# One preamble stage for a two-sort edge ordering: interleaved sorts, in-tile rank on TensorE, sorted edges placed by a one-hot product

**Profile.** How to read it: one execution, slowest core, us unless ns; L and a number is a source line. 1 busy time by engine, 2 the same in 40 slices (tenths; PEclk the granted TensorE clock), 3 DMA queues, 4 the chain that set the end, 5 groups by cost and what they waited for, 6 DMA issues and landing times. The chain is left out here.

```text
span 1923.7 us, 26809 instructions
## 1 busy us (share of the span) xinstructions
PE 1398.3 (73%) x7772; PEld 1175.5 (61%) x7772; DVE 1235.7 (64%) x3477; ACT 937.7 (49%) x1778; POOL 1107.5 (58%) x1132
## 2 busy tenths in 40 slices
PE   6780429999996899999489999654333309999833
PEld 3470128888885788888368888543222208888822
DVE  8670626666663777776289999374444319999865
ACT  2220204444442676776266666266565544444376
POOL 5776676767753577876433232267777753344236
PEclk9755759999998799999789999756566659999955
DMA  2000135666654567774545554587777543333212
GB/s 56 1 2 2 2 104 190 221 220 219 222 194 175 207 238 248 256 253 174 214 152 205 193 195 170 155 286 264 261 258 261 197 144 94 87 87 88 60 55 113
DMA packets 110519, 313.79 MB, mean 163 GB/s; under 512 B 46178, under 2 KB 47666, under 8 KB 110404
## 3 DMA queue, kind: packets, MB, share of 16 engines
q0 software_dynamic: 64000, 184.08, 29.2%
q1 hardware_dynamic: 46404, 128.34, 19.0%
HBM read 161.28 MB, written 156.47 MB: 165 GB/s over the span
## 5 line engine op out<-in xcount | busy, mean ns | idle before, releaser
L885 PE MATMUL ps_b<-yhi,whi 128*128 128x500 f32 x960 | 390.5, 407 | 8.6 <-DVE ylo L752 8.6
L885 PE MATMUL ps_b<-yhi,wlo 128*128 128x500 f32 x960 | 375.5, 391 | 0.0
L885 PE MATMUL ps_b<-ylo,whi 128*128 128x500 f32 x960 | 374.8, 390 | 0.0
L829 ACT COPY aggT<-ps_b 128x500 f32<-128x500 f32 x240 | 137.9, 574 | 348.0 <-PE ps_b L885 348.0
L781 DVE BATCH_NORM_STATS2 stat<-aggT 128x6 f32<-128x500 f32 x240 | 163.2, 680 | 200.9 <-ACT aggT L829 200.7
L669 POOL DMA_INDIRECT rows<-rows_out,node_at x160 | 189.1, 1182 | 130.7 <-ACT rows_out L834 93.9
L885 PEld LDWEIGHTS ps_b<-yhi,whi 128*128 128x128 f32 x960 | 182.8, 190 | 40.1 <-DVE ylo L752 9.1
L1102 PE MATMUL fin_ps_x<-ident,fin_X 128*127 128x128 f32 (+1 forms) x320 | 77.0, 407 | 179.2 <-DVE fin_xr L1034 165.5
L885 PEld LDWEIGHTS ps_b<-yhi,wlo 128*128 128x128 f32 x960 | 181.4, 189 | 37.8
L885 PEld LDWEIGHTS ps_b<-ylo,whi 128*128 128x128 f32 x960 | 182.5, 190 | 30.8
L1102 PEld LDWEIGHTS fin_ps_x<-ident,fin_X 128*127 128x127 f32 (+1 forms) x320 | 65.6, 295 | 195.5 <-DVE fin_xr L1034 173.1
(11 more groups left out here) (315 smaller groups left out, 3278.4 us busy)
## 6 DMA issues: line engine op xcount, KB each, us to landing
z<-aggT SPq DMA_DIRECT2D x60, 1000.0 KB, 5.2
X<-z SPq DMA_DIRECT2D x40, 1000.0 KB, 5.5
fin_X<-z SPq DMA_DIRECT2D x20, 1000.0 KB, 7.0
rows<-rows_out,node_at POOLq DMA_INDIRECT x160, 3.2
own_row<-in_L_gnn_W SPq DMA_DIRECT2D x2, 1024.0 KB, 10.7
others<-ord_nodeid,ord_place_node POOLq DMA_INDIRECT x80, 2.1
R<-in_x,node_at POOLq DMA_INDIRECT x80, 3.8
G<-rows,srci POOLq DMA_INDIRECT x80, 5.1
```

The costliest lines, as they stand in the source:

```text
L829: nc.scalar.copy(f.aggT[t % 2][:, j, :], f.ps_b[j % 2][:, 0:COLS]).then_inc(x["copied"], 1)
L885: o = nc.tensor.matmul(f.ps_b[j % 2][:, 0:COLS], w[:, c, j * P:(j + 1) * P], y[b % 2][:, c, :], start=(c == 0 and i == 0), stop=(c == C - ...
```

**Old kernel.**

| what | value |
|---|---|
| device time, median of 3 (range) | 1925.26 us (1923.37 to 1925.87) |
| the profiled execution's own time | 1925.44 us |
| its span | 1923.7 us, granted TensorE clock 0.83 of full |
| busy: PE, DVE, ACT, POOL | 1398.3, 1235.7, 937.7, 1107.5 us |
| first instruction of the first layer's stage | 254.87 us |

**Task.**

```python
edge_index = jnp.stack([src, dst])                    # 5000 edges, 10000 nodes, x is 10000 x 512 f32
# block 0: three graph-convolution layers
src, dst = concat(edge_index, loops)
deg  = segment_sum(ones, dst); dinv = rsqrt(deg)
norm = dinv[src] * dinv[dst]
for l in range(3):
    h = x @ W[l].T
    agg = segment_sum(h[src] * norm[:, None], dst) + b[l]
    x = relu(gamma[l] * (agg - mean(agg)) * rsqrt(var(agg) + 1e-5) + beta[l])
x = layernorm(x0 + x)
# block 1: one message-passing layer over the same edges, summed by src, then
x = layernorm(x + block1(x, src, dst, ...))
```

**Modification.**

`place_nodes` is gone. In `order_edges` the two sorts advance together, tile by tile. The rank in a tile is the relu-sum of a product of transposed one-hots (three bf16 matmuls, summed by ScalarE). The sorted edges are not scattered and reloaded: one-hots of the target lane and tile are multiplied in PSUM, and the neighbour columns come from shift matrices. The tables are built in the same stage, and 16 instead of 28 fetches of node numbers are made ahead of layer 0. The core of the diff (`advance`, `looks`, `new` and `starts` only gain a sort index; the node listing is the same 80 DMAs over 4 semaphores instead of 8):

```diff
 # gpsimd
+            ge(pool, ranked_nodes, 1)
+            for c in range(NC):                      # 80 listings, now ahead of the payload copies
...
-            for t in range(ET):
-                ge(pool, sent[t % 8], 16 * (t // 8))
-                pool.indirect_dma_start(a.by_dst, bass.IndirectOffsetOnAxis(ap=s.place_dst[:, t:t + 1], axis=0),
-                                        s.pay4[:, t, :], None).then_inc(sent[t % 8], 16)
+            pool.wait_ge(ids, 1)
+            pool.wait_ge(free, 1)
+            for i in range(k.early_ids):
+                ge(pool, taken[i % 4], 16 * (i // 4))
+                pool.indirect_dma_start(k.node_at[:, i:i + 1], None, a.others,
+                                        bass.IndirectOffsetOnAxis(ap=k.free_row[:, i:i + 1], axis=0),
 # vector
+            heads(0)
...
+            heads(1)
...
-            def ranks(i, t):
-                nc.vector.scalar_tensor_tensor(s.junk[t % 2][:], s.keyrow[i][:, t * P:(t + 1) * P], s.keyf[i][:, t:t + 1],
-                                               k.after[:], ALU.is_equal, ALU.mult,
-                                               accum_out=s.rank[i][:, t:t + 1]).then_inc(ranked[i], 1)
+            for t in range(ET + 1):
+                for i in range(2):
+                    if t < ET - 1:
+                        advance(i, t)
+                    if t >= 1:
+                        looks(i, t - 1)
...
+            for q in range(ET // CH):                # 4 parts of 10 tiles
+                part = slice(q * CH, (q + 1) * CH)
+                v.link(nc.vector.tensor_tensor(s.hot_tile[:, part, :], k.count[:, 0:ET].unsqueeze(1).to_broadcast([P, CH, ET]),
+                                               s.tilef[:, part].unsqueeze(2).to_broadcast([P, CH, ET]), ALU.is_equal))
+                nc.vector.tensor_tensor(s.hot_lane[:, part, :], k.count[:].unsqueeze(1).to_broadcast([P, CH, P]),
+                                        s.lanef[:, part].unsqueeze(2).to_broadcast([P, CH, P]), ALU.is_equal).then_inc(lanes_hot, 1)
+                for n, value in enumerate(values):
+                    nc.vector.tensor_tensor(s.words[:, part, n, :], s.hot_tile[:, part, :],
+                                            value[:, part].unsqueeze(2).to_broadcast([P, CH, ET]), ALU.mult).then_inc(tiles_hot, 1)
...
 # tensor
+            def turn(i, q):
+                ge(pe, turned_out, 2 * q + i)
+                for x in range(4):
+                    nc.tensor.transpose(s.ps_t[:, x * P:(x + 1) * P], s.hot_lo[i][:, 4 * q + x, :], k.identb[:])
+                for x in range(4):
+                    t = nc.tensor.transpose(s.ps_t[0:NC, (4 + x) * P:(5 + x) * P], s.hot_col[i][:, 4 * q + x, :], k.identb[:])
+                t.then_inc(turned, 1)
+            def rank(i, t):
+                at = slice(t * P, (t + 1) * P)
+                pe.wait_ge(turned_out, 2 * (t // 4) + i + 1)
+                ge(pe, ranked[i], t)
+                nc.tensor.matmul(s.ps_rank[i][:, 0:P], s.lo_turned[i][:, at], s.lo_turned[i][:, at], start=True, stop=False)
+                nc.tensor.matmul(s.ps_rank[i][:, 0:P], s.col_turned[i][0:NC, at], s.col_turned[i][0:NC, at], start=False, stop=False)
+                nc.tensor.matmul(s.ps_rank[i][:, 0:P], k.identb[:], s.mask[:], start=False, stop=True).then_inc(rank_ps[i], 1)
+            for t in range(ET):
+                for i in range(2):
+                    rank(i, t)
+                    look(i, t)
+                    if t + 1 < ET - 1:
+                        new(i, t + 1)
+                if t % 4 == 3 and t // 4 + 2 < G4:
+                    for i in range(2):
+                        turn(i, t // 4 + 2)
+            for t in range(ET):
+                pe.wait_ge(lanes_hot, t // CH + 1)
+                pe.wait_ge(tiles_hot, 4 * (t // CH + 1))
+                c = nc.tensor.matmul(s.ps_cnt[:, 0:4 * ET], s.hot_lane[:, t, :], s.words[:, t, :, :].rearrange("p w t -> p (w t)"),
+                                     start=(t == 0), stop=(t == ET - 1))
...
+            pe.wait_ge(wlo, 2 * C)
+            for n in range(2 * G4):
+                q, which = divmod(n, 2)
+                ge(pe, spread_out, n - 1)
+                for x in range(4):
+                    i = 4 * q + x
+                    c = nc.tensor.matmul(s.ps_rank[which][:, x * P:(x + 1) * P], k.ident[0:ET, i:i + 1].to_broadcast([ET, P]),
+                                         s.colT[:, which, :], start=True, stop=True)
 # scalar
+            def evict(i, q):
+                at = slice(4 * q * P, 4 * (q + 1) * P)
+                act.wait_ge(turned, 2 * q + i + 1)
+                nc.scalar.copy(s.lo_turned[i][:, at], s.ps_t[:, 0:4 * P])
+                nc.scalar.copy(s.col_turned[i][0:NC, at], s.ps_t[0:NC, 4 * P:8 * P])
+                nc.scalar.copy(s.hot_loT[i][:, at], s.ps_t[:, 0:4 * P]).then_inc(turned_out, 1)
+            for t in range(ET):
+                for i in range(2):
+                    act.wait_ge(rank_ps[i], t + 1)
+                    ge(act, ranked[i], t - 1)
+                    nc.scalar.activation(s.junk3[i][t % 2][:], s.ps_rank[i][:, 0:P], ACT.Relu, bias=s.minus1[:, 0:1],
+                                         accum_out=s.rank[i][:, t:t + 1]).then_inc(ranked[i], 1)
 # build
-        k.early_ids = 28
+        k.early_ids = 16
```

More of the change, by code:

```diff
@@ L143, in order_edges @@
     key_in = [m.sem(f"ord_key_in{i}") for i in range(2)]
-    raw_in, par_in, end_in = m.sem("ord_raw_in"), m.sem("ord_par_in"), m.sem("ord_end_in")
+    raw_in, par_in, end_in, plain_in = (m.sem(f"ord_{n}") for n in ("raw_in", "par_in", "end_in", "plain_in"))
     w_in = [m.sem(f"ord_w_in{i}") for i in range(2)]
     hot = [m.sem(f"ord_hot{i}") for i in range(2)]
[L147 to L153, removed]
+    turned, turned_out, counted, pre_in, pre_ps = (m.sem(f"ord_{n}") for n in ("turned", "turned_out", "counted", "pre_in", "pre_ps"))
+    root, inverses, vec, ranked_nodes = (m.sem(f"ord_{n}") for n in ("root", "inverses", "vec", "ranked_nodes"))
+    new_ps, base, look_ps, looked, rank_ps, ranked = ([m.sem(f"ord_{n}{i}") for i in range(2)]
+                                                      for n in ("new_ps", "base", "look_ps", "looked", "rank_ps", "ranked"))
+    lanes_hot, tiles_hot, sorted_ps, sorted_out, near_ps = (m.sem(f"ord_{n}") for n in ("lanes_hot", "tiles_hot", "sorted_ps", "sorted_out", "near_ps"))
+    srcs, ids, free, free_in, free_ps = (m.sem(f"ord_{n}") for n in ("srcs", "ids", "free", "free_in", "free_ps"))
+    cols, colsT, colsT_out, spread, spread_out, conts, sels = (m.sem(f"ord_{n}") for n in ("cols", "colsT", "colsT_out", "spread", "spread_out", "conts", "sels"))
     signs, signed, wt, whi, wlo = (m.sem(f"ord_{n}") for n in ("signs", "signed", "wt", "whi", "wlo"))
[L155 to L158, removed]
+    listed = [m.sem(f"ord_listed{i}") for i in range(4)]
+    taken = [m.sem(f"ord_taken{i}") for i in range(4)]
+    mrow3 = s.mrow[:].rearrange("p (t n) -> p t n", n=P)
+    CH = 10
     with nc.Block() as block:
@@ L177, in _ @@
             sp.dma_start(a.by_src[m.EPAD:m.EPAD + 1, 0:2], s.minus[0:1, 0:2]).then_inc(end_in, 16)
+            for r in range(4):
+                ge(sp, listed[r], 16 * (NC // 4))
+            sp.dma_start(k.node_at[0:m.PPT, ET:2 * ET],
+                         a.others[0:m.FREE, :].rearrange("(p t) o -> p (t o)", t=ET)).then_inc(plain_in, 16)
+            sp.wait_ge(plain_in, 16)
             sp.wait_ge(end_in, 16)
@@ L279, in looks @@
                 ge(dve, looked[i], t - 1)
[L280 to L283, removed]
+                nc.vector.scalar_tensor_tensor(s.junk[i][t % 2][:], s.ps_look[i][:, NC:2 * NC], 1.0, s.hot_col[i][:, t, :],
+                                               ALU.mult, ALU.mult, accum_out=s.dinv[i][:, t:t + 1])
+                nc.vector.scalar_tensor_tensor(s.junk2[i][t % 2][:], s.ps_look[i][:, 0:NC], 1.0, s.hot_col[i][:, t, :],
                                                ALU.mult, ALU.mult, accum_out=s.pos[i][:, t:t + 1]).then_inc(looked[i], 1)
[L286 to L296, removed]
             for i in range(2):
@@ L300, in _ @@
             nc.vector.memset(k.eps[:], LN_EPS)
+            v.link(nc.vector.memset(s.minus1[:], -1.0))
+            dve.wait_ge(made, 1)
             heads(0)
-            dve.wait_ge(made, 6)
+            dve.wait_ge(made, 8)
             nc.vector.tensor_scalar(s.lanes[:], k.part[:], float(P - 1), None, ALU.is_lt)
[L304 to L309, removed]
+            nc.vector.tensor_scalar(s.lane127[:], k.part[:], float(P - 1), None, ALU.is_equal)
+            nc.vector.tensor_scalar(s.unt[:], s.nodef[:], float(m.N), None, ALU.is_ge)
+            nc.vector.tensor_copy(k.identb[:], k.ident[:])
+            v.link(nc.vector.tensor_scalar(s.mask[:], k.after[:], 2.0, -2.0, ALU.mult, ALU.add))
+            heads(1)
+            nc.vector.tensor_copy(s.keyf[0][:], s.key[0][:])
+            v.link(nc.vector.tensor_copy(s.keyf[1][:], s.key[1][:]))
```

(181 more changed lines are left out.)

255 lines of the change are left out of this document (53 added, 202 removed).

**Forecast.** It took GpSimd's indirect DMAs to bound the preamble, the path then passing to the other engines; layer 0 beginning 43 us earlier and 1 us for moved fetches gave 1925 - 43 + 1 = 1883 us, range 1860 to 1906.

**Effect.** Change in run time: -3.6%.

The changed kernel takes 1854.88 us (1854.25 to 1855.96) against 1924.63 us for the kernel before on the same chips: ratio 0.9637, 95% interval 0.9627 to 0.9648, or 69.8 us less. The profiled execution has a span of 1853.1 us against 1923.7 us, a difference of 70.6 us.

A forecast was written before the change was run, and what follows sets the result against it.

The forecast's parts named there:

- the queue: Preamble on GpSimd: indirect DMAs bound it; removing 40 edge scatters saves 51 us, plus the barrier and reload behind them.
- the path would pass to the other engines: Preamble: listings end near 137 us, free rows are known near 166 us, so the other engines replace GpSimd as the path.
- the moved fetches: Layer 0: twelve fetches moved there are 23 us of GpSimd, which waits 54.6 us there; 1 us was taken as cost.
- the stage's tail: Free rows to layer 0: weight splits and tables 41 us beside 16 fetches, barrier 5; layer 0 begins near 212 us.
- the slow case: TensorE at its lower clock, every eviction in its way: loop 130 us, product 45, spread 60, layer 0 near 268, time 1940.
- the one-hot product and the short VectorE chain add 42 us: After the sorts' loop: 40 tiles of two fp32 passes, about 0.8 us a tile, plus VectorE; free rows near 166 us.
- 8 * 10 + 2 * 6.4 = 93 us: Both sorts' loop: about 1.6 us per tile on TensorE, evictions about 3.5 us per four tiles; ends near 124 us.

**Why the prediction was right in direction and wrong in size.**

I forecast 1883 us with a range of 1860 to 1906 us; the kernel takes 1854.9 us, 69.8 us less than before where I had forecast 42.

**The main cause.** Before the change GpSimd's in-order queue of indirect DMAs (80 listings of node numbers, 40 scatters of sorted edges, 28 fetches of node numbers), with a barrier and a reload from device memory in it, set when layer 0 could begin (254.9 us). The change takes the scatters and the reload out of that queue, and its interleaved loop keeps the other engines short enough to replace it as the path: layer 0 begins at 188.9 us. Both halves are needed. With the 40 scatters alone put back the changed kernel took 1887.0 us, 32 us more; with the reload put back too, 1893.2 us, 6 us more again; with the two sorts run one after the other and everything else as changed, 1918.8 us, only 0.3% less than before the change instead of 3.6%. The gains do not add, since two chains meet: GpSimd is done with its listings and copies at 136.8 us, the engines have the free rows at 142.

One part of the change was taken back by no run: the rank within a tile, moved from VectorE to TensorE. Before, VectorE was busy in all 29 us of the first sort's looks (third number: its busy time), so interleaving alone would have found it full there; that is read from the trace of the kernel before.

```profile
30.00:59.00 29.00, 23.43 (x117) 16.94 (x116) 29.00 (x273) 0.48 (x1) 22.25 (x23) 0.88 0.02 2
```

**The sum of the 66.0 us ahead of layer 0.** Putting back the scatters moved the start of layer 0 by 32.8 us, the reload by 5.8 us more. The remaining 27.4 us are the fetches of node numbers: 28 of them took 201.9 to 250.1 us, 48.3 us, and now 16 take 142.9 to 163.8 us, 20.9 us; a difference of 27.4 us (they started 2.7 us later than with scatters and reload put back, and the barrier behind them was 2.8 us shorter, which cancels). Twelve fetches fewer are 12 * 1.31 = 16 us of it. Most of the rest is that seven of the old fetches took 2.5 us each instead of 1.0, beside a VectorE that was busy for 24.3 of 25 us (206 to 231 us). This last share is read from the traces; no run isolated it. One of the seven, in the kernel before:

```profile
211.93 2.52 POOL L506 DMA_INDIRECT node_at<-others,free_row  x1 [0.30 <-issue]
```

The barrier between the two old stages was put back by no run either. From the last scatter to the first fetch passed 18.1 us before the change and 9.9 us with scatters and reload put back; most of these 8 us does not show in the sum, because GpSimd's listings now start 5.9 us later (28.6 against 22.7 us).

**Right: the queue, and that the path would pass to the other engines.** GpSimd waits 6.1 us for VectorE's free rows in the changed kernel.

**Right: the moved fetches are nearly free in layer 0.** I allowed 1 us; layer 0 takes 363.7 us against 364.1. In the kernel before, with only this edit, layer 0 began 14.8 us earlier, took 365.0 us, and the kernel took 1908.6 us.

**Right in size, partly by luck: the stage's tail.** From the free rows to layer 0 I took 41 + 5 = 46 us; it is 188.9 - 142 = 47 us. I gave no working for the 41 us of weight splits and tables. I had kept TensorE's lower clock level for the slow case, with 60 us for the spread of the tables, and the tail did run at that level. Most of it, in the changed kernel (TensorE busy 31.7 of 32 us, granted clock 0.50):

```profile
155.00:187.00 32.00, 31.71 (x149) 31.41 (x148) 16.68 (x49) 10.76 (x19) 7.23 (x8) 0.50 0.01 1
```

The kernel before was granted 0.98 from 206 to 231 us, in its tables. What the tail would take at full clock, no run shows.

**Wrong, the largest term: "the one-hot product and the short VectorE chain add 42 us".** They take 26 us, from 115.8 us (end of the loop) to 142 us. I costed a tile of the product as two fp32 passes at near their mean duration, 0.8 us, one after the other: 32 us for 40 tiles, all on TensorE. The matmuls overlap. In the changed kernel 80 of them with a mean of 336 ns keep TensorE busy for only 13.7 us, 0.17 us each, and the product runs from 121.9 to 136.7 us, 14.8 us. TensorE's timeline:

```profile
121.85 10.86 PE L481 MATMUL ord_ps_cnt<-ord_area,ord_hot_loT 128*128 128x160 f32 x60 [6.39 <-DVE ord_area L345]
133.71 2.96 PE L481 MATMUL ord_ps_cnt<-ord_area,ord_hot_loT 128*128 128x160 f32 x20 [1.00 <-DVE ord_area L345]
```

It waits 6.4 us for VectorE's one-hots before it can start and 1.0 us before its last quarter. VectorE builds them from 117.7 to 133.6 us, 15.9 us, and the last quarter of the product follows: by these rows the product's end is set by VectorE's work, for which my sum had no term. A better reading of the matmuls was at hand before: 80 look matmuls with a mean of 383 ns were busy 22.7 us, 0.28 us each. At that price the product is 22.7 us instead of 32, still 9 us more than TensorE was busy with it. The Trainium skill, page Perfetto Trace Analysis, section Tensor Engine Instruction, says that a matmul's reported end is an estimate from its size. That the mean duration is no price shows in the rows above: 336 ns, while 60 matmuls take 10.86 us from the first start to the last end, 0.18 us each.

**Wrong, the second term: "8 * 10 + 2 * 6.4 = 93 us" for the loop.** It takes 84.4 us (31.4 to 115.8). Four pairs of tiles without evictions take 4 * 1.35 = 5.4 us instead of 6.4, at a granted clock of 0.90 to 1.00: again the matmuls overlap where I had added their means. The groups with evictions come to (84.4 - 2 * 5.4) / 8 = 9.2 instead of 10 us.

**What these leave.** 16 and 8.6 us are 24.6 of the 28 us by which I missed. About 4 us lie behind layer 0: from the first statistics of layer 1 to the end 1300.5 us against 1304.7 us, in stages whose code did not change. The kernel before with 16 early fetches shows 1304.8 us there too, and all six traces of the changed kernel and its variants show 1298.9 to 1301.5 us, so it goes with the family of kernels and hardly with chance. 3 of the 4 us lie behind the statistics of the third layer (685.4 against 688.4 us to the end); what makes them stays open.

**What the traces alone had not told of interleaving.** Run one sort after the other, the changed loops took 1.71 us a tile at a granted clock of 0.50, the lower of TensorE's two levels, 1.2 GHz; with six matmuls added per tile, whose result nobody reads, the clock was 0.96 to 1.00, a tile 1.35 us, and the kernel 1894.9 instead of 1918.8 us. Interleaved, a pair of tiles takes the same 1.35 us. So by these runs interleaving is worth 64 us: about 24 us by the clock that the fuller TensorE is granted, and the other 40 us by filling one sort's chain with the other's work. The 24 us are a lower bound if the added matmuls cost time of their own.

**What to carry to other kernels.**

Price a pipelined matmul by the spacing of starts, or by its group's busy time over its count, not by its mean duration; and price what feeds it too (here VectorE's one-hots, 15.9 us against 13.7 us of product). Before crediting a change with what it removes, write down when each of the other chains would be done: here the queue's end (137 us) and the engines' end (142 us) fell nearly together, and undoing either half loses 32 or 64 us. A chain that bounces between TensorE and VectorE pays twice, in its latency and in the clock that TensorE is granted while it waits; a second independent chain in the gaps pays back both.

**What the runs showed of the hardware.**

**An indirect DMA of GpSimd slows beside VectorE, in `tensor_tensor` too.** In the changed kernel, listings that overlap the building of the one-hots, all of it `tensor_tensor` on fp32 in SBUF, take up to 2.19 us instead of 0.97 (timeline of GpSimd, then of VectorE):

```profile
118.12 0.97 POOL L219 DMA_INDIRECT others<-ord_nodeid,ord_place_node  x1 [0.30 <-issue]
119.40 1.21 POOL L219 DMA_INDIRECT others<-ord_nodeid,ord_place_node  x1 [0.30 <-issue]
120.91 1.15 POOL L219 DMA_INDIRECT others<-ord_nodeid,ord_place_node  x1 [0.31 <-issue]
122.37 2.19 POOL L219 DMA_INDIRECT others<-ord_nodeid,ord_place_node  x1 [0.30 <-issue]
```

```profile
122.23 1.49 DVE L342 TENSOR_TENSOR ord_hot_loT<-count,ord_lanef 128x1280 f32<-128x1280 f32 x1
```

The Trainium skill, page SBUF — State Buffer, section Who interferes with whom, says that copies, casts and `tensor_scalar` of VectorE can lock GpSimd out, and that `tensor_tensor` with both inputs in SBUF contends with GpSimd's reads but was not seen to stall its DMAs. Here the indirect form was stalled; that it reads its row numbers from SBUF would explain it, and no run tested that. In the kernel before, a 5.5 us `tensor_tensor` at 64.2 us had a listing of 5.1 us beside it. When VectorE had gaps of 1.7 us between its table operations, as with 28 fetches in the changed kernel, a fetch took 1.0 to 1.3 us.

**The granted clock does not follow the busy share of the page.** In three 28 us stretches of the loop TensorE was busy 20.2 to 20.5 us at a clock of 0.90 to 1.00 when the sorts were interleaved (198 to 208 matmuls), and 20.8 to 21.3 us at 0.50 when they ran one after the other (113 to 120 matmuls): at the lower clock each matmul is longer, so the busy digit is no sign of the clock. In the changed kernel's tables (155 to 187 us) TensorE was busy for 31.7 of 32 us, and the clock was 0.50.
